# Two stages of a graph transformer: token pass on ScalarE with shorter routing, expert tiles sorted by choice

## The chip, the cores and the metric

One core of one Trainium2 chip runs the whole program. The metric is device microseconds of one execution. The core has five engines with queues of their own, which wait for each other only by semaphores: TensorE (PE), VectorE (DVE), ScalarE (ACT), GpSimd (POOL) and SyncE (SP), which here only starts DMAs.

## The reference, cut to what matters

Two layers of a graph network (6250 nodes, 200000 edges, 256 channels, f32), each with a graph convolution, a linear attention and a feed-forward part. Only the last part, a mixture of 8 experts with the two best per token, is touched:

```python
xn = _layernorm(x)                       # x here: [6250, 256]
x = x + _L1_gnn_ref(xn, ...) + _L1_mix_ref(xn, ...)
x = x + _L1_ffn_ref(_layernorm(x), ...)  # below, t = _layernorm(x)
logits = t @ router_w.T; probs = softmax(logits)
rw, re = top_k(probs, 2); rw = rw / max(rw.sum(-1), 1e-12)
out = t
for e in range(8):                       # combine: rw at the two chosen experts, else 0
    h = gelu(t @ w1[e] + b1[e]); y = h @ w2[e] + b2[e]
    out = out + combine[:, e:e+1] * y
```

So the result is x + t + the two weighed expert rows of each token.

## The kernel before, in words

The nodes lie in 49 tiles of 128 rows (the last has 106). Seven earlier stages end with `acc` (128 x 49 x 256 in SBUF), which holds x times the node's degree, and `rdeg`, one over the degree. Each stage ends in a barrier (`phase_end`, L551): every engine drains and waits for the other four. The order of work inside a stage is written out by hand, the same loop on each engine with its own offsets; nothing plans it. The two last stages are those of the change.

**Token pass** (49 tiles, unrolled, `deep()`, L626: step u works on tiles u, u-1, u-2, u-3). ACT copies `acc` times `rdeg` into `c_x3` (L1166, three buffers). DVE takes mean and variance (L1884 to L1888), POOL the power -0.5 (L929), DVE then normalizes into a row of a ring of 20, `x4` (L1879), and adds both into `acc` (L1881), which SP writes to the output (L817). PE transposes `x4` (L1949, a helper), ACT copies that out of PSUM (L1162), PE multiplies with the router weights (L2369), DVE copies the 8 logits (L1891).

Routing is done per batch of `RB` = 5 tiles, on DVE, in seven parts (`route`, L1787 to L1844), spread over the steps after the batch: softmax over 8 (ACT has the exp, L1169), the best and second best with ties to the lower expert, the sum of picks so far, then, from a rank that PE counts with a triangular matrix (`ranks`, L2347), each token's two rows in a table `xs_d` in HBM. The table has a region for each half of the tokens (tiles 0 to 24, 25 to 48) and in it one for each expert. POOL scatters each token row (256 values, its number, the code of its first expert and two weights, 260 words) to both places (L922), two indirect DMAs a tile. After each half, `tables` (L1846) lists the table's tiles (57 for each half, `NST` = 114) with their expert; SP fills the unused ends with zero rows (L810) and, before the first output write, the spare tiles (L804, 18 DMAs, behind the loads of the expert weights, L796 to L799).

**Expert pass** (`expert_tiles`, L523: bodies of `SPB` = 6 tiles, one body written out and then a hardware loop; at each body's start every engine loads the tiles' rows or experts into registers, `windows`, L575). Tiles of the two halves alternate. SP loads a tile into one of three buffers `s_x` (L833), when PE has transposed and DVE has weighed the tile three before. PE transposes (L1949), DVE copies (L1932), PE makes the hidden layer (L2402) with weights that ACT copies to a fixed place (L1192), ACT adds the bias with the gelu (L1182), PE makes the output (L2411), DVE adds the bias (L1910) and multiplies with the weight (L1914). DVE has worked out that weight and the token number in three small instructions (`weigh`, L1916 to L1922), since a tile may hold first and second choices. POOL adds the rows to the output by an indirect DMA that adds in HBM (L948). It waits until the one of two tiles before, of the same half, has landed (L946): both may hold the same token.

Of the kernel before, what the change touches and what calls it, by code (L numbers as in the profile page):

```python
# [19 lines left out]
I32 = mybir.dt.int32  # L20
# [35 lines left out]
RB = 5  # L56
NBT = -(-NT // RB)
XR = 4 * RB
XW = C + 4
HT = 25  # L60
HB = HT // RB
CAPT = HT + 1
NSH = (2 * HT * P + NE * (P - 1)) // P
NST = 2 * NSH
SPB = 6
SPARE = NSH - -(-2 * (N - HT * P) // P)
# [4 lines left out]
def build(nc, x, src, dst, etype, gnn0_w, gnn0_root, gnn0_bias, mix_wqkv, mix_wq_t, mix_wproj, mix_bproj,  # L71
# [5 lines left out]
    with ctx:  # L77
# [11 lines left out]
        for steps in (  # L89
# [8 lines left out]
                "c_x3 c_st c_ag c_var c_rstd c_xn c_x4_t c_x4t c_x34 c_r c_r_mm"):  # L98
# [37 lines left out]
        for lane, first, count_, then_ in (  # L136
                ("early_0", "ct_oh", 2 * NT * CPT, "s_t_mm"), ("early_1", "ct_mm", NT * CPT, "s_xt"), ("early_2", "g0_toh", NPR + 3, "s_h_mm"),
                ("early_3", "g0_look_mm", NPR + 2, "s_h"), ("early_4", "g0_wsel", NPR + 1, "s_y_mm"), ("early_5", "g0_wgt", NPR + 1, "s_y"),
                ("early_6", "edges_in", 48, "s_out"), ("early_7", "w0_in", 16 * 9, "w_moe_in"), ("early_8", "gate_w", 4, "s_t"),
                ("early_9", "gate_w_mm", 2, "s_wt"), ("early_a", "gate_b", 1, "r_sel"), ("early_b", "kmax", 1, "r_pos"),  # L140
                ("early_c", "kmax_mm", 1, "r_rank_mm"), ("early_d", "negmax", 1, "r_tiles"), ("early_e", "zerob", 1, "r_count_mm")):
            take_turns(lane, first, count_)
            take_turns(lane, then_, 0)
        for step_ in ("g0", "g1"):
            for h in range(RS):
                take_turns(f"rows{h}", f"{step_}_rows{h}", 16 * GRP * len(range(h, G, RS)))

# [26 lines left out]
        acc = sb("acc", [P, NT, C])  # L174
# [256 lines left out]
        pick = [ar.take(NT * 8).rearrange("p (t e) -> p t e", e=8) for _ in range(2)]  # L431
        picked = ar.take(NT * 8, BF16).rearrange("p (t e) -> p t e", e=8)
        seen = ar.take((NBT + 1) * 8, BF16).rearrange("p (b e) -> p b e", e=8)
        seen_f = ar.take(8)
        r_all = [ar.take(RB * 8).rearrange("p (t e) -> p t e", e=8) for _ in range(3)]
        r_each = [ar.take(RB) for _ in range(6)]
        desc8 = ar.take(8)
        base8 = ar.take(16)
        upto8 = ar.take(64).rearrange("p (e j) -> p e j", j=8)
        r_nt = ar.take(8)  # L440
        r_nti = ar.take(8, I32)
        r_ct = ar.take(8)
        r_jump = ar.take(8)
        r_past = ar.take(NSH * 8, FP32, 1).rearrange("p (i e) -> p i e", e=8)
        r_row = ar.take(NSH, FP32, 1)
        r_code = ar.take(NST, FP32, 1)
        code = ar.take(NST)
        tok_i = ar.take(NT, I32)
        r_exp8 = ar.take(64).rearrange("p (e j) -> p e j", j=8)
        posf = ar.take(NT * 2).rearrange("p (t k) -> p t k", k=2)  # L450
# [19 lines left out]
        c_x3 = [ar.take(C) for _ in range(3)]  # L470
        c_x4t = [ar.take(C) for _ in range(2)]
        c_stats = [ar.take(6) for _ in range(2)]
        c_mv = [ar.take(2) for _ in range(2)]
        c_veps = [ar.take(1) for _ in range(2)]
        c_rstd = [ar.take(1) for _ in range(2)]
# [8 lines left out]
        x4_at = ar.at  # L484
        x4_all = ar.take(XR * XW).rearrange("p (t c) -> p t c", c=XW)
        x4_toks = x4_all.bitcast(I32)
        x4 = [x4_all[:, i, 0:C] for i in range(XR)]
        ar = Arena(x4_at)
        s_x = [ar.take(XW) for _ in range(3)]
        s_t = [ar.take(C) for _ in range(3)]  # L490
        s_y = [ar.take(C) for _ in range(3)]
        s_tok = [ar.take(1, I32) for _ in range(SPB)]
        s_wt = [ar.take(2) for _ in range(SPB)]
        ar = Arena(after_c)
        assert ar.at <= after_norm0
        s_xt = [ar.take(C) for _ in range(3)]
        s_h = [[ar.take(P) for _ in range(KC)] for _ in range(3)]
        s_w1 = [ar.take(KC * C) for _ in range(3)]
        assert ar.at < after_norm0
# [23 lines left out]
        def expert_tiles(eng):  # L523

            yield 0
            with eng.Fori(1, NST // SPB) as i:
                yield i
# [155 lines left out]

        heads = lambda v, h=8: v.rearrange("p (h g) -> p h g", h=h)
# [4 lines left out]
        def _(sp):  # L689
# [111 lines left out]
            for half in range(2):  # L801
                for j in range(SPARE):
                    first = (half * RH + NE * CAPT + j) * P
                    sp.dma_start(xs_d[first:first + P, :], zero_t).then_inc(sem("x4_zero"), 16)  # L804

            def zero_rest(half):

                sp.wait_ge(*upto("r_tiles", half + 1))
                for row in windows(sp, NE * half, NE, zero_row, (REG - 1) * P):
                    sp.dma_start(xs_d[bass.ds(row, P), :], zero_t).then_inc(sem("x4_zero"), 16)  # L810

            for t in range(NT):
                if t == HT + RB:
                    zero_rest(0)
                sp.wait_ge(*upto("c_x34", t + 1))
                r = rows_of(t)
                sp.dma_start(out[t * P:t * P + r, :], acc[0:r, t, :]).then_inc(sem("s_out"), 16)  # L817
            zero_rest(1)
            sp.wait_ge(*upto("x4_zero", 16 * 2 * (SPARE + NE)))
            sp.wait_ge(*upto("s_out", 16 * NT))  # L820
            if phase_end(sp):
                return

            for i in expert_tiles(sp):
                at_ = windows(sp, i * SPB, SPB, tile_row, REG - 1)
                for h in range(SPB):
                    q = i * SPB + h
                    if due(q - 2):
                        sp.wait_ge(*upto("s_t_mm", q - 2))
                        alone(sp)  # L830
                        sp.wait_ge(*upto("s_wt", 3 * (q - 2)))
                        alone(sp)
# [1634 lines left out]
```

## Time and profile before

| | us |
|---|---|
| median of 3 runs (5553.68 to 5557.56) | 5553.94 |
| profiled execution, its own time | 5558.98 |
| its span | 5557.2 |
| token pass | 5048.6 to 5265.0 of the span |
| expert pass | 5265.0 to 5557.2 |

The page counts, for the whole span, PE 4077.2 us busy (73%), POOL 3419.5 (62%), DVE 2681.1 (48%), ACT 1575.7 (28%). A timeline row has the start and the length of an instruction, engine, line, operation and what it writes and reads; in brackets stand the idle time before it and what ended that. A chain is followed back from the last instruction; "issue" in it is time in which the engine waited for nothing that the profile shows, and an engine with q (POOLq) is its sequencer. Landing is the time from the start of a DMA's issue to its arrival.

### The profile page before, as it was taken

Reading aid. Unit: us, or ns where it says so; the run is one execution under the profiler, and the core shown is the slowest. Engines: PE = TensorE matmul, PEld = TensorE weight load, DVE = VectorE, ACT = ScalarE, POOL = GpSimd, SP = SyncE. Lnnn points to the kernel's source line nnn. Section 1 sums busy time; section 2 is a strip of 40 time slices with the busy share of each in tenths; the row PEclk is TensorE's granted clock in tenths of the full one; section 3 lists DMA queues with packets and bytes.
Section 4 is the critical chain, followed back from the end, with each engine's and each line's share of the span. In section 5 each row is a group of like instructions: output and inputs, shape, how many; then the busy total and the mean of one; then the engine's idle time right before and its main releaser. Section 6 shows DMA issues by size and latency. Waiting matters only on the chain. (4 is left out here: it accounts for less than half of the span.)

```text
span 5557.2 us, 96583 instructions
## 1 busy us (share of the span) xinstructions
PE 4077.2 (73%) x18597; PEld 2915.6 (52%) x18600; DVE 2681.1 (48%) x8840; ACT 1575.7 (28%) x3752; POOL 3419.5 (62%) x3615
## 2 busy tenths in 40 slices
PE   4999777777777777775989667677766666665388
PEld 2555455566655555554557444445544444444276
DVE  6888655556556566665974222222211111115666
ACT  0222111111100000000323444545544444442144
POOL 0111477777777777775101677777777777775566
PEclk8999889889898899987999899999888888886599
DMA  2333344555555555554215433333333333334365
GB/s 78 131 124 132 125 139 140 140 141 142 144 148 159 160 159 159 163 152 117 82 66 162 121 112 112 113 112 113 112 112 113 113 114 113 113 106 141 106 105 90
DMA packets 400009, 692.10 MB, mean 125 GB/s; under 512 B 96784, under 2 KB 276544, under 8 KB 392948
## 3 DMA queue, kind: packets, MB, share of 16 engines
q0 software_dynamic: 171648, 436.03, 28.7%
q10 hardware_dynamic: 135244, 125.67, 7.6%
q1 hardware_dynamic: 93032, 129.42, 7.3%
q8 instruction: 34, 0.56, 0.0%
q14 instruction: 51, 0.42, 0.0%
HBM read 559.68 MB, written 131.64 MB: 124 GB/s over the span
## 5 line engine op out<-in xcount | busy, mean ns | idle before, releaser
L2067 PE MATMUL bank<-arena 128*128 x7040 | 2047.9, 444 | 1089.5 <-SPq L512 882.4
L2067 PEld LDWEIGHTS bank<-arena 128*128 128x128 f32 x7040 | 1480.5, 219 | 1528.4 <-issue 1309.4
L679 POOL DMA_INDIRECT arena<-y_table,arena x1564 | 1492.6, 954 | 486.3 <-issue 463.1
L679 POOL DMA_INDIRECT arena<-z_table,arena x1564 | 1479.0, 946 | 492.3 <-issue 471.2
L1431 DVE TENSOR_TENSOR acc<-acc,bank 128x256 f32 x880 | 367.4, 417 | 1230.0 <-PE bank L2067 1212.6
L1117 ACT ACTIVATE arena<-iota,dl_t 128x128 f32<-128x128 f32 x1768 | 558.6, 387 | 276.3 <-PE bank L2329 274.1
L1475 DVE TENSOR_SCALAR arena<-iota,dl_t,arena 128x128 f32<-128x128 f32 x1764 | 501.2, 361 | 61.0 <-DVE arena L1470 33.2
L1121 ACT ACTIVATE arena<-arena,ones 128x512 f32<-128x512 f32 x442 | 318.9, 722 | 308.5 <-PE bank L2067 271.1
L878 POOL TENSOR_TENSOR arena<-arena,mhalf 128x1 f32<-128x1 f32 x49 | 50.2, 1025 | 515.3 <-DVE arena L1351 515.3
L2033 PE MATMUL bank<-arena 128*128 128x512 f32 x784 | 359.5, 613 | 8.4 <-issue 8.3
L1446 DVE TENSOR_SCALAR arena<-arena,node_at 128x512 bf16<-128x512 uint16 x443 | 166.2, 375 | 306.9 <-DMA arena<-dst_rows 296.4
L1355 DVE TENSOR_TENSOR arena<-iota,dl_t 128x512 bf16<-128x512 f32 x441 | 302.4, 686 | 6.3
L948 POOL DMA_INDIRECT out_x<-arena x114 | 176.6, 1549 | 125.3 <-DVE arena L1914 50.2
L1949 PE MATMUL bank<-ident,arena 128*128 128x128 f32 x718 | 159.9, 308 | 119.8 <-DVE arena L1879 61.8
L2033 PEld LDWEIGHTS bank<-arena 128*128 128x128 f32 x784 | 148.7, 195 | 180.9 <-issue 180.9
L1355 DVE TENSOR_TENSOR arena<-iota,typ_t 128x32 bf16<-128x32 f32 x884 | 176.0, 199 | 107.2 <-issue 99.5
L969 ACT ACTIVATE arena<-bank 128x512 f32<-128x512 f32 x196 | 117.1, 597 | 373.2 <-PE bank L2033 373.2
L2076 PEld LDWEIGHTS bank<-rc,arena 128*128 128x128 bf16 x1768 | 112.6, 102 | 156.7 <-issue 106.5
L1461 DVE TENSOR_TENSOR arena<-arena,bank 128x96 f32<-128x96 bf16 x441 | 109.3, 248 | 163.6 <-PE bank L2076 107.8
L1949 PEld LDWEIGHTS bank<-ident,arena 128*128 128x128 f32 x718 | 91.7, 152 | 183.0 <-DVE arena L1879 60.6
L1037 ACT ACTIVATE arena<-bank 128x256 f32<-128x256 f32 x49 | 18.8, 384 | 523.6 <-PE bank L2142 523.6
L899 POOL TENSOR_TENSOR arena<-arena,mhalf 128x1 f32<-128x1 f32 x49 | 26.9, 549 | 222.5 <-DVE arena L1351 222.5
(401 smaller groups left out, 5115.0 us busy)
## 6 DMA issues: line engine op xcount, KB each, us to landing
arena<-dst_rows ACTq DMA_DIRECT2D x444, 128.0 KB
y_table<-arena SPq DMA_DIRECT2D x49, 1024.0 KB, 4.3
arena<-xn_t ACTq DMA_DIRECT2D x196, 128.0 KB
arena<-y_table,arena POOLq DMA_INDIRECT x1564
arena<-z_table,arena POOLq DMA_INDIRECT x1564
arena<-xn_by_expert SPq DMA_DIRECT2D x114, 130.0 KB, 2.4
xn_t<-arena ACTq DMA_DIRECT2D x98, 128.0 KB, 2.6
slice_weights_t<-arena ACTq DMA_DIRECT2D x49, 256.0 KB, 2.0
```

Of the source, the lines that this page charges most:

```text
L679: pool.indirect_dma_start(out=ring[:, at_:at_ + C], out_offset=None, in_=table, in_offset=bass.IndirectOffsetOnAxis(ap=idx_s[:, k:k + 1], ...
L948: pool.indirect_dma_start(out=out[:, :], out_offset=bass.IndirectOffsetOnAxis(ap=s_tok[h][:, 0:1], axis=0), in_=s_y[h % 3], in_offset=None ...
L969: act.activation(ysb[s_][:, 512 * b_:512 * b_ + 512], bank[b_][:, :], ACT.Copy).then_inc(sem("n0_y_act"), 1)
L1117: act.activation(sq[:, j, :], iota[:, :], ACT.Square, scale=-1.0, bias=span(dl_t, g * GRP + j, 1)).then_inc(sem("g1_sq"), 1)
L1121: act.activation(oh[h], sq, ACT.Relu, scale=-1.0, bias=ones[:, 0:1]).then_inc(sem("g1_oh"), 1)
L1355: return dve.tensor_tensor(v, iota[:, 0:wide].unsqueeze(1).broadcast_to([P, GRP, wide]), span(values, g * GRP, GRP).unsqueeze(2).broadcast ...
L1431: dve.tensor_tensor(at(acc, w), at(acc, w), bank[h % 2][:, 0:C], ALU.add).then_inc(sem(pre + "_add"), 1)
L1446: dve.tensor_scalar(oht[h], drow[h], col(node_at, g), None, ALU.is_equal).then_inc(sem("g0_oh"), 1)
L1475: dve.tensor_scalar(woh[b_][:, j, :], iota[:, :], span(dl_t, g * GRP + j, 1), wgt[b_][:, j:j + 1], ALU.is_equal, ALU.mult).then_inc(sem("g ...
L1949: last = pe.transpose(dst_[:, P * k:P * k + P], src_[:, P * k:P * k + P], ident[:, :])
L2033: last = mm(bank[b_][:, :], xnt[s_][:, P * k:P * k + P], w_all[:, k, 512 * b_:512 * b_ + 512], start=k == 0, stop=k == KC - 1)
L2067: last = mm(bank[h % 2][:, 0:C], lhs[:, j, :], rows_, start=j == 0, stop=j == GRP - 1)
```

## The change

Token pass. ACT no longer makes `c_x3`. DVE takes the statistics of `acc` itself and works out three numbers per row from them, in three small instructions, and ACT makes both results from `acc` by scale and bias: the pass-through row `c_x34` (four buffers, which SP writes out; ACT waits for the write of four tiles before) and, in place, the normalized row. ACT also copies the logits. Rows of `acc` are 259 words, so that the token number and the two weights lie beside the row and POOL scatters from there; the ring of 20 is gone. Routing goes in seven batches (8, 8, 8, 8, 8, 6, 3) without the softmax: the best logit, the next, and one exp of their difference. Both picks are ranked at once, each choice as 8 columns of 16. In a batch's turn POOL scatters one tile a step, choice 0 and choice 1 behind each other, from step 17 on.

Expert pass. The table's two regions are the choices and no longer the halves: 56 tiles of first choices, then 56 of second ones (`NST` = 112), in bodies of 8. There is no barrier between the stages. SP begins when all first-choice scatters have landed. Four buffers stand in place of three, eight for `s_x`, which holds a tile until its rows have been added to the output. `weigh` is gone. POOL waits for landings only between the two choices. The number of the loop bodies is 14, two of them written out.

```diff
-RB = 5
-HT = 25
-NSH = (2 * HT * P + NE * (P - 1)) // P
+BATCH = (8, 8, 8, 8, 8, 6, 3)
+NSH = (N + NE * (P - 1)) // P
-SPB = 6
+SPB = 8
+HALF = NSH // SPB
@@ ACT, token pass
-                    act.activation(c_x3[t % 3], acc[:, t, :], ACT.Copy, scale=rdeg[:, t:t + 1]).then_inc(sem("c_x3"), 1)
+            for (_, _, ta, tb, tc), u in first_tiles():
+                if ta is not None:
+                    act.wait_ge(*upto("c_small", 3 * (ta + 1)))
+                    if due(ta - 3):
+                        act.wait_ge(*upto(f"s_out{ta % 4}", 16 * (ta // 4)))
+                    act.activation(c_x34[ta % 4], acc[:, ta, :], ACT.Identity, scale=c_scale[:, ta, 2:3], bias=c_scale[:, ta, 1:2]).then_inc(sem("c_x34"), 1)
+                    act.wait_ge(*upto("c_x34", ta + 1))
+                    act.activation(acc[:, ta, :], acc[:, ta, :], ACT.Identity, scale=c_scale[:, ta, 0:1], bias=c_scale[:, ta, 1:2]).then_inc(sem("c_x4"), 1)
+                if tb is not None:
...
+                    act.activation(c_x4t[tb % 2], bank[4 + tb % 2][:, 0:C], ACT.Copy).then_inc(sem("c_x4t"), 1)
+                if tc is not None:
+                    act.wait_ge(*upto("c_r_mm", tc + 1))
+                    act.activation(logits[:, tc, :], bank[6 + tc % 2][:, 0:8], ACT.Copy).then_inc(sem("c_r"), 1)
@@ DVE, token pass: parts of a batch in steps first + size + 5 to + 8
-                    dve.tensor_scalar(x4[t_ % XR], c_x3[t_ % 3], c_mv[s_][:, 0:1], c_rstd[s_], ALU.subtract, ALU.mult).then_inc(sem("c_xn"), 1)
-                    dve.tensor_tensor(at(acc, t_), c_x3[t_ % 3], x4[t_ % XR], ALU.add).then_inc(sem("c_x34"), 1)
+                    dve.tensor_tensor(c_scale[:, ta, 0:1], r, rdeg[:, ta:ta + 1], ALU.mult).then_inc(sem("c_small"), 1)
+                    dve.tensor_scalar(c_scale[:, ta, 1:2], c_mv[:, ta, 0:1], r, nrdeg[:, ta:ta + 1], ALU.mult, ALU.mult).then_inc(sem("c_small"), 1)
+                    dve.tensor_scalar(c_scale[:, ta, 2:3], r, rdeg[:, ta:ta + 1], rdeg[:, ta:ta + 1], ALU.mult, ALU.add).then_inc(sem("c_small"), 1)
@@ POOL, token pass
+                for b_ in range(NBT):
+                    if u == BFIRST[b_] + BATCH[b_] + 9:
+                        waiting += range(BFIRST[b_], BFIRST[b_] + BATCH[b_])
+                if waiting:
+                    give(waiting.pop(0))
...
-            if phase_end(pool):
-                return
@@ POOL, expert pass
-                    if due(q - 1):
-                        earlier = (h + 1) % 3
-                        pool.wait_ge(*upto(f"s_yout{earlier}", 16 * ((q - 2 - earlier) // 3 + 1)))
-                        alone(pool)
+            for q in range(NSH):
+                pool.wait_ge(*upto("s_y", q + 1))
+                add_out(q % SPB)
+            for j in range(4):
+                pool.wait_ge(*upto(f"s_yout{j}", 16 * NSH // 4))
+            with pool.Fori(HALF, 2 * HALF) as i:
@@ SP
+            sp.wait_ge(*upto("r_tiles", 3))
+            zero_rest(0)
+            sp.wait_ge(*upto("x4_zero0", 16 * (SPARE + NE)))
+            sp.wait_ge(*upto("x4_out0", 16 * NT))
+            for i, k in expert_tiles(sp):
...
-                    if due(q - 2):
-                        sp.wait_ge(*upto("s_t_mm", q - 2))
-                        sp.wait_ge(*upto("s_wt", 3 * (q - 2)))
-                    sp.dma_start(s_x[h % 3], xs_d[bass.ds(at_[h] * P, P), :]).then_inc(sem(f"s_in{h % 3}"), 16)
+                    if due(i):
+                        sp.wait_ge(*upto(f"s_yout{h % 4}", 16 * (2 * i + h // 4 - 1)))
+                    sp.dma_start(s_x[h], xs_d[bass.ds(at_[h] * P, P), :]).then_inc(sem(f"s_in{h}"), 16)
+                if isinstance(i, int) and i == 0:
+                    zero_rest(1)
@@ DVE, expert pass: the weight is read from the row (k: the choice)
+                if due(q - 3):
+                    dve.wait_ge(*upto(f"s_yout{h % 4}", 16 * ((q - h % 4) // 4)))
+                dve.tensor_scalar(s_y[h % 4], s_t[h % 4], s_x[h][:, C + 1 + k:C + 2 + k], None, ALU.mult).then_inc(sem("s_y"), 1)
-            def weigh(q, h):
```

## Rows read from the trace of the kernel before

**Rows 1.** By windows: busy us (xcount) of PE, PEld, DVE, ACT, POOL, clock, DMA share, GB/s.
```profile
5048.60:5265.00 216.40, 84.05 (x355) 64.09 (x355) 152.51 (x676) 41.00 (x109) 128.74 (x150) 0.50 0.41 135
5265.00:5557.20 292.20, 248.69 (x1596) 206.45 (x1596) 181.78 (x684) 132.07 (x343) 176.58 (x114) 0.97 0.59 96
```

**Rows 2.** Timeline of DVE, token pass, the same step five tiles apart: start us, us.
```profile
5204.12 0.41 DVE L1879 TENSOR_SCALAR arena<-arena 128x256 f32<-128x256 f32 x1
...
5221.96 0.41 DVE L1879 TENSOR_SCALAR arena<-arena 128x256 f32<-128x256 f32 x1
```

**Rows 3.** Timeline of POOL where it never waits, rsqrt to rsqrt.
```profile
5195.77 0.57 POOL L929 TENSOR_TENSOR arena<-arena,mhalf 128x1 f32<-128x1 f32 x1
...
5198.98 0.59 POOL L929 TENSOR_TENSOR arena<-arena,mhalf 128x1 f32<-128x1 f32 x1
```

**Rows 4.** Chain that ended last, end of the token pass: start us, us, what.
```profile
5246.04 0.96 POOL xn_by_expert L922
...
5247.31 1.57 POOL xn_by_expert L922
...
5250.73 6.12 issue
5256.85 8.08 POOLq L554
...
5265.87 2.10 DMA arena<-xn_by_expert
5268.02 1.21 PE bank L1949 x4
```

**Rows 5.** Timeline of PE, hidden matmuls, expert pass.
```profile
5274.73 1.06 PE L2402 MATMUL bank<-arena 128*128 128x128 f32 x8
...
5276.71 1.06 PE L2402 MATMUL bank<-arena 128*128 128x128 f32 x8
...
5412.34 1.11 PE L2402 MATMUL bank<-arena 128*128 128x128 f32 x8
...
5415.28 1.15 PE L2402 MATMUL bank<-arena 128*128 128x128 f32 x8 [0.58 <-DVE arena L1932]
...
5543.83 1.13 PE L2402 MATMUL bank<-arena 128*128 128x128 f32 x8
```

**Rows 6.** Timeline of POOL, expert pass.
```profile
5407.65 1.55 POOL L948 DMA_INDIRECT out_x<-arena  x1 [0.61 <-issue]
...
5412.33 1.55 POOL L948 DMA_INDIRECT out_x<-arena  x1 [0.82 <-DMA out_x<-arena]
```

**Rows 7.** Waits of the SP queue, expert pass: us in total, times, longest.
```profile
SPq L512 <- DVE arena L1922: 155.5, 93, 4.2
```

**Rows 8.** Groups by line, token pass: busy us, mean ns, idle before.
```profile
L1166 ACT ACTIVATE arena<-acc,rdeg 128x256 f32<-128x256 f32 x49 | 24.3, 498 | 7.5 <-DVEq L554 7.5
...
L1884 DVE BATCH_NORM_STATS2 arena<-arena 128x6 f32<-128x256 f32 x49 | 20.5, 419 | 0.0
...
L1810 DVE TENSOR_TENSOR arena<-arena 128x40 f32<-128x40 f32 x18 | 3.6, 200 | 0.6
```

**Rows 9.** Timeline of ACT and PE, one tile of the token pass.
```profile
5175.23 0.69 PE L1949 MATMUL bank<-ident,arena 128*128 128x128 f32 x2
...
5175.96 0.38 ACT L1162 ACTIVATE arena<-bank 128x256 f32<-128x256 f32 x1 [1.53 <-PE bank L1949]
...
5176.60 0.99 PE L2369 MATMUL bank<-arena 128*128 128x8 f32 x4 [0.68 <-DVE arena L1891]
```

**Rows 10.** SP's timeline and the landing of L804, start of the token pass.
```profile
5057.55 10.76 SPq L804 DMA_DIRECT2D xn_by_expert<-arena  x18
...
DMA to landing us min/median/max: 6.6/8.3/9.1
```

**Rows 11.** Landing of L922's scatters: the last tile's first one, and all.
```profile
DMA to landing us min/median/max: 5.0/5.0/5.0
...
DMA to landing us min/median/max: 2.4/2.6/7.6
```

More of the change, by code:

```diff
@@ L430, in build @@
         logits = ar.take(NT * 8).rearrange("p (t e) -> p t e", e=8)
[L431 to L436, printed above, removed]
+        pick = ar.take(NT * 16, BF16).rearrange("p (t k e) -> p t k e", k=2, e=8)
@@ L800, in _ @@
             sp.wait_ge(*upto("zero_t", 3))
-            for half in range(2):
+            for k in range(2):
                 for j in range(SPARE):
[L803 to L810, printed above, removed]
+                    first = (k * RH + NE * CAPT + j) * P
+                    sp.dma_start(xs_d[first:first + P, :], zero_t).then_inc(sem(f"x4_zero{k}"), 16)
@@ L926, in _, with give @@
-            for _, (t, s, n), _, (td, sd, nd) in deep():
+                pool.indirect_dma_start(
+                    out=xs_d[:, :], out_offset=bass.IndirectOffsetOnAxis(ap=pos[0:r, t, k:k + 1], axis=0),
+                    in_=acc_rows[0:r, t, :], in_offset=None).then_inc(sem(f"x4_out{k}"), 16)
+            def give(t):
+                if t in BFIRST:
+                    pool.wait_ge(*upto("r_pos", BFIRST.index(t) + 1))
+                scatter(t, 0)
+                scatter(t, 1)
+            given, waiting = 0, []
@@ new lines, in _, with add_out @@
+            for t in range(given, NT):
+                give(t)
+            def add_out(h):
+                pool.indirect_dma_start(
+                    out=out[:, :], out_offset=bass.IndirectOffsetOnAxis(ap=s_x[h].bitcast(I32)[:, C:C + 1], axis=0),
+                    in_=s_y[h % 4], in_offset=None, bounds_check=N - 1, oob_is_err=False,
+                    compute_op=ALU.add).then_inc(sem(f"s_yout{h % 4}"), 16)
+            for j in range(4):
+                pool.wait_ge(*upto(f"s_out{j}", 16 * len(range(j, NT, 4))))
@@ L1898, in _ @@
-            for part in range(1, 7):
-                route(NBT - 1, part)
-            tables(1)
-            dve.wait_ge(*upto("r_code_mm", 1))
-            dve.tensor_copy(code, bank[6][:, 0:NST]).then_inc(sem("r_code"), 1)
-            dve.wait_ge(*upto("r_code", 1))
-            if phase_end(dve):
-                return
-            def expert_out(q, h, ex):
+                chain(dve.tensor_scalar(r_past, r_ct, pcol[:, 0:1], None, ALU.is_le))
+                chain(dve.tensor_reduce(r_row[:, 0, :], kv(r_past), AX, ALU.add))
@@ new lines, in _ @@
+                for b_ in range(NBT - 1):
+                    if u == BFIRST[b_] + BATCH[b_] + 7:
+                        ranks(b_)
+            ranks(NBT - 1)
+            mm(bank[2][:, 0:16], ones_b[:, :], seen[:, NBT, :], start=True, stop=True).then_inc(sem("r_count_mm"), 1)
+            pe.wait_ge(*upto("r_row", 1))
+            for v in range(2):
+                for k in range(2):
+                    last = mm(bank[2][0:1, 64 + 128 * v + 64 * k:64 + 128 * v + 64 * k + 64], r_row[:, v, k:k + 1], ident[:, 0:64], start=True, stop=True)
```

521 lines of the change are left out of this document (246 added, 275 removed).

## The prediction

> **What bounds the kernel now.** I read the profile from the outside in. The page first: no engine is busy over the whole span, so the share of busy time decides nothing, and the change touches only the last two stages. The windows of those two [rows 1] give the token pass 216.4 us (5048.6 to 5265.0) and the expert pass 292.2 us. The reader is to see two different machines: in the token pass DVE is busiest (152.5 us), TensorE's granted clock is 0.50 (the 1.2 GHz level) and nobody is full; in the expert pass PE has 248.7 of 292.2 us and runs at 0.97 (near 2.4 GHz). The 5048.6 us before them (gathers paced by POOL) run the same instructions, and I take them at no change.
>
> Token pass, in the timelines. DVE repeats every 17.84 us for five tiles, 3.57 us a tile [rows 2]; some 34 routing instructions lie in it, one per 0.23 us. POOL, when it never waits, needs 3.21 us for one tile: one rsqrt and two scatters [rows 3]; without the rsqrt it issues a scatter each 1.27 us (5246.04 to 5247.31 in [rows 4]). POOL is thus only 0.4 us a tile behind DVE, and its last scatters are on the chain: from 5250.73 the chain [rows 4] holds 6.12 us of waiting for the last landing and 8.08 us of POOL's drain before the barrier, then 0.94 us on SP, a load of 2.10 us and the first transpose at 5268.02.
>
> Expert pass. PE starts tile 2's hidden matmuls at 5274.73 and the last tile's (113) at 5543.83 [rows 5]: 269.1 us for 111 tiles, 2.42 us each. But the two starts at 5274.73 and 5276.71 are 1.98 us apart, so PE alone could do it in 1.98. What holds it: POOL waits until the scatter of two tiles before has landed. Tile q's at 5407.65 lets q+2 go at 5412.33 [rows 6]: 4.68 us for two tiles, 2.34 each. The second is SP, which waits 155.5 us for DVE's weighing (L1922) before it may refill one of three row buffers [rows 7]; PE then waits for the load. The third is a body's start, where the engines load registers: 5412.34 to 5415.28, 2.94 us in place of 1.98 [rows 5].
>
> **The change, part by part.**
>
> *DVE in the token pass.* Three small instructions replace the two 128x256 ones. Per tile: statistics 0.42 [rows 8] and five small ones, each at most the 0.20 of the narrow row in [rows 8]: 1.45 us. Routing is 19 instructions per batch of 8; the old ones have 0.20 us at 40 columns [rows 8], and 64 or 128 columns add 0.03 to 0.1, so 5.1 us per batch, 0.64 a tile. DVE: 2.1 us a tile in place of 3.57, 72 us less over 49 tiles. This isn't what the pass gets.
>
> *ACT and PE.* ACT now scales twice, two passes of 0.5 us [rows 8] a tile, beside the copy of 0.38 and a small one of 0.2: 1.6 to 1.9 us. The loop between both is longer: copy ends 5176.34, router matmuls 5176.60 to 5177.59, transposes 0.69, copy 0.42 [rows 9]: 2.36 us a step. It was hidden behind DVE's 3.57 and sets the pace now until POOL takes over.
>
> *An added wait.* The pass-through row goes into one of four buffers, and ACT's fifth must wait until the first has been written out. SP issues that write behind the weights and the zero tiles: 18 of them took 10.76 us from 5057.55 [rows 10]; 14 remain, so it goes out at 5066.0. Zero tiles landed 6.6 to 9.1 us after issue there [rows 10]; I take 7.5, so ACT stands until 5073.5 (it would come there at about 5063). Queued behind are its own copies for the router, so PE's router matmuls, so DVE's first routing. From 5073.5: six steps of 2.36 until the logits of tile 7, 5087.7; the exp of step 14 at 5095; ranks on PE 5097.5; positions 5098.3; DVE's tile 17 and POOL's rsqrt, then the first scatter at 5100.4. If the write lands at once, it is 5091.
>
> *POOL sets the rest.* Steps 17 to 48 carry a rsqrt and a tile's two scatters: 32 x 3.15 (a little under the 3.21 of [rows 3], since DVE's large instructions beside it are gone) = 100.8, from 5099.8 to 5200.6. Then 16 tiles x 2.53 = 40.5: the last tile's first scatter starts at 5241.1, against 5247.31 now [rows 4]. DVE's tables are done about 16 us after POOL's last rsqrt, under these 43 us of scatters, and with them the zero tiles.
>
> *No barrier.* SP starts when the choice-0 scatters have landed. The last tile's first scatter landed 5.0 us after its start, where the median is 2.6 [rows 11]. I keep the 5.0: it comes with this tile of 106 rows, which doesn't change. 5241.1 + 5.0 = 5246.1; SP 0.94, load 2.15: first transpose 5249.2 [rows 4] in place of 5268.0, 18.8 us earlier. POOL's drain of 8.08 is gone, and so is the wait for the second scatter (5256.85 against 5252.3).
>
> Here a rule is weighed. The row shows 5.0 and 7.6 us for the two scatters of 106 rows. 
>
> *Expert pass.* Two tiles fewer (112). POOL waits no more inside a choice, since no token stands twice in one; at 1.55 us [rows 6] and the 0.3 between two scatters [rows 4] it could do 1.85 a tile. SP has eight row buffers, refilled when the scatter of 8 tiles ago has landed, some 6 us after that tile's matmuls and 6 us before need: hidden. The weighing instructions go from DVE. Left is PE: 1.98 a tile and, once per body of 8 tiles, the register loads: 0.96 us for 6 values [rows 5], 1.3 for 8. (8 x 1.98 + 1.3) / 8 = 2.15. Bounds: 1.98, if all loads hide, and 2.42, today's. Head: 5268.02 to 5274.73, 6.7 us (gelu table, slow clock) stays. Then 109 x 2.15 = 234.4. At the choice boundary POOL waits once for all landings (some 3 us) with four output buffers before DVE; it catches up at 1.85; I add 1.0 for that and the extra body. Tail: 5543.83 to 5557.2 is 13.4, less about 1 for the last landing wait.
>
> *Sum.* 5249.2 + 6.7 + 234.4 + 1.0 + 12.4 = 5503.7 against a span of 5557.2: 53.5 us less, 18.8 before the first transpose, 34.7 behind it (two tiles 4.8, pace 29.4, ends 0.4). The profiled execution took 5558.98 us (1.8 around its span), the median is 5553.94; I take the difference off the median: 5500.4.
>
> *At nothing.* The accumulator's rows grow from 256 to 259 words: same bytes for each instruction; its users in the gathers (L1431, 0.42 us) lie under POOL's pace. Between 0 and 0.02 us on some 1100 instructions, of which few are on a path: 0 to 5 us either way. Table code: hidden under the scatters.
>
> **Rivals.**
> A, old pace: the expert pass stays at 2.42, since PE's waits at 5415.28 name DVE [rows 5], not POOL. For it: ACT and DVE both stand behind register loads. Against it: 4.68 us for two tiles is the measured pace itself. Then 109 x 0.27 more: 5530.
> B, the out write lands early: ACT does not stand; 9 us less, 5491. Against it the 6.6 us minimum.
> C, the feed: POOL's next rsqrt is queued behind two scatters, and DVE, ACT and PE wait for it in turn; if a step costs 3.9 instead of 3.15, 32 x 0.75 = 24 more: 5524. Against it: DVE may run two tiles ahead.
> D, slower: unthrottled, three or more adding scatters and the loads share the DMA engines, and landing grows. DVE may not write output q before scatter q-4 landed, so the pace is (landing + 0.6) / 4: today's 4.68 hides, and it decides from 8.0 us on. The change is paid back at a pace of 2.15 + 53.5/109 = 2.64, a landing of 10.0. At 11 us: 2.9, so 5500 + 82 = 5582. For it: the expert pass has a DMA share of 0.59 at 96 GB/s [rows 1], so at 2.15 it is near 0.67, and these shares hold read and write. Against it: 16 queues at 0.67 leave a third free.
> The page "DMA: Bandwidth & Descriptors", section "Latency and other measured facts", of the Trainium skill gives 0.2 us of HBM access and 2 us at high load; a read and a write each 1.8 longer make an estimate of 8.3 us, short of 10, and the time would be 5508. No run yet shows it.
> E, the change not doing what it says: SP's or DVE's side of a tile still waits for landings, so that the throttle is only moved; that ends as A.
>
> **How the numbers follow.** Forecast 0.55 (own range 5488 to 5515); A with E 0.16; B 0.13; C 0.09; D 0.07. Most of D is past the old time. The range 5482 to 5532 leaves out D, the end of C and part of B with a pace below 2.05. Within 0.2% (11 us, about what a measurement of this kernel tells from no change) needs A and C together or a mild D: 0.04. Slower 0.05, faster 0.91. Predicted: 5500.
>
> **What would show it.** First scatter near 5100, with ACT idle before its fifth scaling for a DMA of the output; POOL steps of 3.1 to 3.2 and then 2.53; first expert transpose near 5249, no drain before it; hidden matmuls 1.98 apart within a body and about 3.3 over its start; POOL waiting for DVE in place of landings. Wrong: a pace of 2.4, DVE waiting for landings (D), or a difference ahead of 5048.

## The result and the profile after

The changed kernel takes 5500.72 us (median of 4 runs, 5498.1 to 5501.51), against 5554.23 for the kernel before in the same job: a ratio of 0.9904, 95% interval 0.9892 to 0.9917. A second job gave 5500.89. The profiled execution took 5500.90 us, its span is 5499.1.

The two stages by windows, the columns as in [rows 1]:

```profile
5047.00:5245.30 198.30, 82.53 (x366) 61.58 (x366) 93.89 (x463) 78.64 (x206) 125.87 (x150) 0.50 0.44 141
5245.30:5499.00 253.70, 228.96 (x1568) 206.39 (x1568) 131.94 (x336) 128.23 (x335) 173.75 (x112) 0.97 0.68 112
```

The cut is put at the first expert transpose. Before, this was at 5268.02 [rows 4], so the token side went from 219.4 us (from 5048.6) to 198.3, and the expert side from 289.2 to 253.7. DVE fell from 152.5 to 93.9 us, ACT doubled, and POOL's busy time is nearly what it was (128.7 and 125.9): it was the engine 0.4 us a tile behind DVE and now, once it scatters, sets the step.

ACT's timeline (start us, us) at its fifth tile, and POOL's first steps with scatters, rsqrt to rsqrt, which answer to [rows 3]:

```profile
5073.08 0.60 ACT L1191 ACTIVATE arena<-acc,arena 128x256 f32<-128x256 f32 x1 [16.39 <-DMA out_x<-arena]
```

```profile
5097.06 1.06 POOL L937 DMA_INDIRECT xn_by_expert<-acc,arena  x1 [0.18 <-issue]
5098.43 0.97 POOL L937 DMA_INDIRECT xn_by_expert<-acc,arena  x1 [0.30 <-issue]
5099.42 0.57 POOL L952 TENSOR_TENSOR arena<-arena,mhalf 128x1 f32<-128x1 f32 x1
5100.18 1.04 POOL L937 DMA_INDIRECT xn_by_expert<-acc,arena  x1 [0.19 <-issue]
5101.52 0.96 POOL L937 DMA_INDIRECT xn_by_expert<-acc,arena  x1 [0.30 <-issue]
5102.51 0.57 POOL L952 TENSOR_TENSOR arena<-arena,mhalf 128x1 f32<-128x1 f32 x1
```

ACT stands 16.4 us for a write of the output, and from 5097 POOL's rows have no idle time other than issue: 3.09 us a step (5099.42 to 5102.51). The chain at the end of the token pass, which answers to [rows 4]; 6.12 of waiting and 8.08 of drain have become one landing:

```profile
5235.77 6.15 DMA xn_by_expert<-acc,arena
...
5242.00 0.53 SPq L591
...
5242.71 2.59 DMA arena<-xn_by_expert
...
5245.35 0.71 PE bank L1960 x2
```

PE's hidden matmuls (L2411), which answer to [rows 5]: tile 2, the last two of a body and the first of the next, and the last tile:

```profile
5252.07 1.05 PE L2411 MATMUL bank<-arena 128*128 128x128 f32 x8
...
5259.98 1.06 PE L2411 MATMUL bank<-arena 128*128 128x128 f32 x8
5261.96 1.06 PE L2411 MATMUL bank<-arena 128*128 128x128 f32 x8
5264.76 1.15 PE L2411 MATMUL bank<-arena 128*128 128x128 f32 x8 [0.66 <-ACT arena L1225]
...
5483.01 1.05 PE L2411 MATMUL bank<-arena 128*128 128x128 f32 x8
```

Inside a body tiles are 1.98 us apart, over this body's start 2.80 (2.8 to 3.2 over most). Tile 2 to tile 111 is 230.9 us, 2.12 a tile, where [rows 5] give 2.42. POOL's waits in the expert pass (total us, times, longest), of the kernel before and of the changed one:

```profile
POOL out_x L948 <- DVE arena L1914: 50.2, 17, 25.8
POOL out_x L948 <- DMA out_x<-arena: 43.4, 43, 1.6
POOL out_x L948 <- issue: 31.7, 54, 1.3
```

```profile
POOL out_x L964 <- issue: 47.3, 99, 2.7
POOL out_x L964 <- DVE arena L1934: 30.1, 13, 14.7
```

The waits for landings are gone. The prediction expected POOL to wait for DVE in their place; mostly it doesn't, 99 of its 112 waits are short ones named issue.

### The profile page after: what moved, and what is told of

Same layout as the page of the kernel before. It is cut to its first block, busy times and chain, and to the rows that moved or that the text cites. A ratio compares the mean times of both kernels' runs of the same rounds, so it can differ in the third digit from the quotient of the medians.

```text
span 5499.1 us, 95070 instructions
## 1 busy us (share of the span) xinstructions
PE 4061.2 (74%) x18582; PEld 2919.9 (53%) x18583; DVE 2572.8 (47%) x8279; ACT 1609.5 (29%) x3841; POOL 3414.2 (62%) x3613
## 4 chain that ended last, share of the span: by engine, by line
POOL 47%; issue 24%; PE 20%; DMA 4%; DVE 2%; SPq 1%; POOLq 1%; ACTq 0%; ACT 0%; DVEq 0%
POOL arena L693 45%; PE bank L2044 6%; DMA arena<-y_table,arena 3%; POOL xn_by_expert L937 2%; PE bank L2222 2%; PE bank L2272 2%; PE bank L2213 2%; PE bank L2411 1%; PE bank L2027 1%; PE bank L2420 1%; PE bank L1960 1%; PE bank L2059 1%; PE bank L2284 1%; ACTq L591 0%; PE bank L2203 0%
## 5 line engine op out<-in xcount | busy, mean ns | idle before, releaser
L1066 ACT ACTIVATE arena<-bank 128x256 f32<-128x256 f32 x49 | 18.8, 384 | 535.6 <-PE bank L2153 520.3
L1960 PE MATMUL bank<-ident,arena 128*128 128x128 f32 x616 | 122.3, 281 | 53.4 <-DMA arena<-xn_by_expert 39.5
```

What stands on the lines that cost most here:

```text
L1960: last = pe.transpose(dst_[:, P * k:P * k + P], src_[:, P * k:P * k + P], ident[:, :])
```

## The experiments

The start of the token pass wanders between executions (5040 to 5057 us), since the gathers before it do. So beside the medians this table cuts each profiled execution at the same five places: start of the token pass (POOL's first instruction), first scatter, last scatter, the first and the last tile's hidden matmuls, end of the span. Only the stretches are compared. The changed kernel's two traces differ by 1.0 us to the first scatter and by 0.1 or less in the rest; in kernels whose edit does not touch the expert pass, "to last hidden" goes up to 1.8 us over 236.4, so less than that is read as no change.

| kernel | median us | to first scatter | to last scatter | to first hidden | to last hidden | to the end | sum |
|---|---|---|---|---|---|---|---|
| before | 5554.23 | 33.0 | 167.5 | 20.1 | 274.5 | 13.4 | 508.5 |
| after | 5500.72 | 50.0 | 140.6 | 9.0 | 236.4 | 16.1 | 452.1 |
| after, second time | 5500.89 | 51.0 | 140.6 | 9.0 | 236.5 | 16.0 | 453.2 |
| e_zeros_late | 5491.22 | 41.2 | 140.6 | 9.0 | 236.5 | 16.1 | 443.4 |
| e_all_late | 5486.41 | 34.8 | 140.6 | 9.0 | 237.8 | 16.1 | 438.3 |
| e_barrier | 5506.18 | 49.3 | 140.6 | 15.6 | 237.5 | 16.0 | 459.0 |
| e_landing | 5531.82 | 49.9 | 140.6 | 9.0 | 268.4 | 20.4 | 488.3 |
| e_before_six | 5545.37 | 32.9 | 167.2 | 20.0 | 264.0 | 14.5 | 498.6 |
| e_dve_pad | 5498.70 | 50.4 | 141.3 | 9.0 | 238.2 | 16.1 | 455.0 |
| e_last_first | 5500.61 | 49.8 | 141.4 | 6.7 | 237.2 | 16.0 | 451.1 |

### What holds the start of the token pass

e_zeros_late moves these lines behind the 36th output write:

```diff
-            sp.wait_ge(*upto("zero_t", 3))
-            for k in range(2):
-                for j in range(SPARE):
-                    first = (k * RH + NE * CAPT + j) * P
-                    sp.dma_start(xs_d[first:first + P, :], zero_t).then_inc(sem(f"x4_zero{k}"), 16)
             for t in range(NT):
...
                 sp.dma_start(out[t * P:t * P + r, :], c_x34[t % 4][0:r, :]).then_inc(sem(f"s_out{t % 4}"), 16)
+                if t == 35:
...
```

> The changed kernel, with the 14 zero-row DMAs of SyncE moved from before the first output write to behind the 36th. Theory 1 (their issue, 7.4 us, keeps the first output write back, and with it ScalarE, which stood 16.4 us at its fifth tile): the first write issues at about 5056, ScalarE resumes about 7 us earlier, the first scatter comes at about 5090 in place of 5097, and the time is 5493 to 5494, -7. Theory 2 (the write lands late because 5 MB of expert weights lie ahead of it in the same queues): the write is issued earlier but lands only some 5 us earlier at most, since only the zero tiles' 1.8 MB are gone: -2 to -5. Theory 3 (GpSimd's later work hides the late start): 0.

5491.22, ratio to before 0.9888 (0.9871 to 0.9904). ACT's stand in the trace:

```profile
5066.40 0.60 ACT L1192 ACTIVATE arena<-acc,arena 128x256 f32<-128x256 f32 x1 [7.58 <-DMA out_x<-arena]
```

It fell from 16.4 to 7.6 us, the first scatter came 8.8 us earlier from the stage's start, and everything behind moved with it, all other stretches within 0.1 us (median -9.5). SP's first write goes out 7.6 us earlier in the stage (at 5057.93, where ACT resumes 8.5 us later, against 5063.40 and 9.7): theory 1 has 7.6 us of it, theory 2 the other 1.2.

e_all_late also takes the expert weights from ahead of the writes:

```diff
-            sp.dma_start(w1_sb, w1.rearrange("e (k p) n -> p e k n", p=P)).then_inc(sem("w_moe_in"), 16)
-            sp.dma_start(w2_sb, w2.rearrange("e (k p) n -> p e k n", p=P)).then_inc(sem("w_moe_in"), 16)
...
+                if 4 <= t < 20:
+                    e = (t - 4) % 8
+                    dst_, src_ = (w1_sb, w1) if t < 12 else (w2_sb, w2)
+                    sp.dma_start(dst_[:, e, :, :], src_[e].rearrange("(k p) n -> p k n", p=P)).then_inc(sem("w_moe_in"), 16)
```

> The changed kernel, with nothing ahead of the first output writes: the zero-row DMAs go behind the 36th write, the expert weights are loaded in 256 KB pieces, one behind each of the writes 5 to 20. If the work ahead of the first write is the whole cause of ScalarE's stand (16.4 us), the first scatter comes 15 to 16 us earlier, at about 5082, GpSimd keeps its step of 3.09 us, and the time is 5485, -16. If the weights only jam the later writes instead, ScalarE stands 5 to 8 us around tiles 9 to 24, and the gain is -8 to -11. If GpSimd hides the start, 0.

5486.41, ratio 0.9879 (0.9863 to 0.9896). The first scatter comes 34.8 us after the stage's start, 15.3 earlier than in the changed kernel, and ACT's waits up to the last scatter name no DMA any more:

```profile
ACT arena L1195 <- DVE arena L1913: 56.2, 32, 11.5
ACT arena L1229 <- issue: 9.6, 1, 9.6
ACT arena L1202 <- PE bank L1964: 8.2, 16, 1.6
ACT arena L1210 <- DVE arena L1861: 3.2, 1, 3.2
```

SP's rows show how the loads hold it. The load of the small first bias (`b1_c`), issued behind the two weight loads in the changed kernel and with nothing large just ahead of it in e_all_late:

```profile
5049.34 6.05 SPq L818 DMA_DIRECT2D arena<-in_b  x1
```

```profile
5058.38 0.43 SPq L821 DMA_DIRECT2D arena<-in_b  x1
```

So the stand was what lay ahead of the first write, 8.8 us of it the zero tiles and 6.5 the weights and biases, and nothing of it was hidden: POOL, once started, has no idle time in which to catch up. The first scatter of the changed kernel comes 17.0 us later in the stage than that of the kernel before (50.0 and 33.0 in the table); 15.3 of these are this stand, a price of the added wait. The median gains 14.3.

### The barrier

```diff
             sp.wait_ge(*upto("x4_out0", 16 * NT))
+            if phase_end(sp):
+                return
```

and the same on the other four engines, behind their token pass.

> The changed kernel with the barrier between the token pass and the expert pass put back on all five engines (SyncE's after its wait for the first-choice scatters). My theory: GpSimd's drain behind its back-to-back scatters takes about as long as before (14.2 us from the end of the last scatter to SyncE's release): first transpose at about 5256.8 in place of 5245.35, time 5512, +11.5. Rival (the drain only waits for the last landing, which SyncE waits for anyway): +2 to +4. Rival (the registers of the first body, read behind the barrier, cost more): +14.

5506.18, ratio 0.9913 (0.9896 to 0.9929): +5.5 on the median, +6.6 between last scatter and first hidden matmuls. My +11.5 was too much, the rival's +2 to +4 too little. The chain, from POOL's last scatter (5237.71) on:

```profile
5249.10 0.52 SPq L591
...
5249.80 2.19 DMA arena<-xn_by_expert
...
5252.04 0.70 PE bank L1969 x2
```

SP is released 9.8 us after that scatter's end (5239.26 to 5249.1). The scatter landed 7.3 us after its start, at 5245.0, so the drain outlasts the last landing by 4 us. In the kernel before POOL first waited 6.12 us for the landings and then drained for 8.08, 14.2 together: there the drain came behind the wait. The barrier alone costs 6.6 us; the other 4.5 of the 11.1 us between "last scatter" and "first hidden" (20.1 to 9.0) go with POOL's wait for all landings ahead of its drain, as far as these two traces tell.

### What sets the pace of the expert pass

e_landing gives POOL its old wait back, in both loops:

```diff
                 pool.wait_ge(*upto("s_y", q + 1))
+                if q > 1:
+                    pool.wait_ge(*upto(f"s_yout{(q - 2) % 4}", 16 * ((q - 2) // 4 + 1)))
                 add_out(q % SPB)
```

> The changed kernel, with GpSimd waiting in the expert pass, before each adding DMA, until the one of two tiles before has landed, as the kernel before did. Theory of the prediction (this wait set the old pace of 2.42 us a tile): the pace goes from 2.12 to 2.34 to 2.42, the time up by 24 to 33 us, less up to 4 us if the last drain gets short again: 5521 to 5534. Rival (the pace came from VectorE without the three small instructions and from rows loaded eight tiles ahead, while the landing wait was hidden): +0 to +5. Both in part: +8 to +18.

5531.82, ratio 0.9965 (0.9951 to 0.9979): +31.1. First to last hidden is 268.4 us for 111 tiles, 2.42 each. That is close to the 2.43 that the kernel before has by the same stretch (274.5 us, 113 tiles), although here there are eight row buffers and no weighing on DVE. POOL's waits, and two pieces of the chain, one landing each (start us, us):

```profile
POOL out_x L964 <- DMA out_x<-arena: 56.1, 41, 2.4
POOL out_x L964 <- DVE arena L1938: 36.5, 21, 14.7
```

```profile
5430.87 4.23 DMA out_x<-arena
...
5435.93 3.94 DMA out_x<-arena
```

From one scatter to the one two tiles later it is the landing, 3.9 to 4.2 us, and some 0.8 until POOL's next start; the median of two tiles is 4.80, 2.40 each. Landings are 59.2% of this kernel's chain between tile 2's and the last hidden matmuls. PE's own waits (25.4 us in 42 times) name the loads of rows, since SP refills a row buffer only when its tile has landed: the same limit seen from PE.

The counterpart starts from the kernel before and gives it six row buffers:

```diff
-                    if due(q - 2):
-                        sp.wait_ge(*upto("s_t_mm", q - 2))
+                    if due(q - 5):
+                        sp.wait_ge(*upto("s_t_mm", q - 5))
...
-                    sp.dma_start(s_x[h % 3], xs_d[bass.ds(at_[h] * P, P), :]).then_inc(sem(f"s_in{h % 3}"), 16)
+                    sp.dma_start(s_x[h], xs_d[bass.ds(at_[h] * P, P), :]).then_inc(sem(f"s_in{h}"), 16)
```

> The kernel before, with six buffers for the tile rows in the expert pass in place of three (SyncE waits for the tile five before rather than two before); GpSimd still waits for the landing of two tiles before. Theory of the prediction (the landing wait sets the pace): the pace stays 2.42 us a tile and the time 5549 to 5554, -4 to 0. Rival (SyncE's refill of three buffers, whose waits stand on the chain of before once a body, sets the pace): -20 to -30, 5525 to 5533. Both in part: -5 to -15.

5545.37 against 5554.39, ratio 0.9983 (0.9974 to 0.9993): -9. PE's waits in the expert pass, before, and with six buffers (first two rows of each):

```profile
PE bank L1949 <- DMA arena<-xn_by_expert: 35.7, 19, 27.0
PE bank L2402 <- DVE arena L1932: 14.2, 18, 1.3
```

```profile
PE bank L2404 <- DVE arena L1934: 17.7, 18, 1.3
PE bank L1951 <- DVE arena L1934: 8.0, 13, 0.9
```

Of the 35.7 us 27.0 are the stage's start; the other 18 waits for a load, 8.7 us, are about one per body. They are gone, and the pace falls from 2.43 to 2.34, which is 4.68 us for two tiles, the landing wait of [rows 6] by itself. The chain between tile 2's and the last hidden matmuls, before and with six buffers, says which limit ended last:

```profile
by line: PE bank L2402 20.3%; PE bank L2411 17.0%; DMA arena<-xn_by_expert 17.0%; issue 10.2%; DVEq L577 7.7%; DVE arena L1910 6.4%; PE bank L1949 4.8%; DVE arena L1932 3.9%; DVE arena L1919 3.0%; DMA out_x<-arena 1.7%; DVE arena L1922 1.5%
```

```profile
by line: DMA out_x<-arena 52.9%; issue 12.3%; PE bank L2404 11.9%; PE bank L2413 10.8%; PE bank L1951 2.4%; DVEq L579 2.3%; POOL out_x L950 1.6%; DVE arena L1934 1.2%; DVE arena L1912 1.0%; DVE arena L1916 0.7%; POOLq L950 0.4%; POOLq L948 
```

In the kernel before, the landings (`out_x`) have 1.7% of it and the loads of rows (`xn_by_expert`) 17.0%, with DVE's register loads (L577) and weighing ahead of them; with six buffers the landings have 52.9%. So both of the causes that I had named were there, but not in the order in which I had put them: the late loads and the bodies' starts set the old pace, and the landing wait was a floor 0.09 us a tile under it. Taking the loads away alone gives 10 us; putting the landing wait back alone takes 32. No run takes only the landing wait from the kernel before; by this chain it would have gained little as long as the loads were late.

### Does VectorE matter in the token pass?

```diff
+                    for _ in range(2):
+                        chain(dve.tensor_copy(s_y[t % 4], s_t[t % 4]))
```

> The changed kernel with two more 128x256 copies on VectorE in each of the 49 token steps, each waited for: some 0.4 to 0.5 us each, 40 to 49 us of VectorE's time. If GpSimd's two scatters and its power set the step (3.09 us), VectorE goes from 1.23 to about 2.2 us a step and stays under it: 0 to +4, the last from the steps before the first scatter (which follow PE and ScalarE at 2.0). Rival (VectorE's routing parts are on the path of the step): +15 to +40.

The copies took 0.3 us each (median 0.29), less than I had assumed. DVE's busy time in the 142 us behind the first scatter rises from 65.8 to 84.4 us (windows of the two kernels, busy PE, PEld, DVE, ACT, POOL):

```profile
5097.00:5239.00 142.00, 59.66 (x272) 44.53 (x270) 65.79 (x321) 53.58 (x145) 115.22 (x129) 0.50 0.39 129
```

```profile
5090.00:5232.00 142.00, 60.10 (x271) 44.38 (x270) 84.35 (x388) 54.10 (x146) 115.30 (x130) 0.50 0.38 129
```

First to last scatter is 141.3 in place of 140.6, the median 5498.70. Some 30 us of work on DVE cost at most 3 (sum 455.0 against 452.1 and 453.2): it isn't on the path.

### The last landing

e_last_first scatters tile 48, of 106 rows, before tiles 46 and 47:

```diff
+            for t in (NT - 1, NT - 3, NT - 2):
+                scatter(t, 0)
+                scatter(t, 1)
```

> The changed kernel with the last tile (106 rows) scattered before tiles 46 and 47, so that the last first-choice scatter has 128 rows. The 106-row scatter took 1.57 us to issue and landed 6.15 us after it, the 128-row ones landed after 2.6. If SyncE's first load waits for exactly that landing, it comes 3.0 to 3.5 us earlier and so does the end: 5497. If the landing was long only because it was the last of 98 in the queue, whichever tile it is: 0.

5500.61, no change that the medians can tell. In the trace the last first-choice scatter, now of 128 rows, lands after 3.82 us in place of 6.15:

```profile
5242.18 3.82 DMA xn_by_expert<-acc,arena
```

SP's first load comes 0.9 us earlier counted from the first scatter, since the last first-choice scatter itself is issued later (the 106-row scatters take 1.57 us to issue either way, and now both lie ahead of it). Neither of my two theories is right as it stands, and the landings of single scatters in this trace say why. The first one of 106 rows (5235.88), and the very last of all 98 (5243.45, 128 rows):

```profile
DMA to landing us min/median/max: 6.1/6.1/6.1
```

```profile
DMA to landing us min/median/max: 2.9/2.9/2.9
```

The 106-row scatter lands as late in front of others as it did at the end (6.15), and the last in the queue lands close to the median of 2.7. So the place at the queue's end costs little, and the 3.5 us over the median go with the 106 rows. But whatever is issued behind the two 106-row scatters lands late too, less so each time: after 4.8, 4.7, 3.82 and 2.9 us. That is why moving them two tiles forward gained so little; moving them further forward was not tried.

```profile
5252.50:5256.00 3.50, 0.00 (x0) 0.00 (x0) 0.00 (x0) 0.00 (x0) 0.00 (x0) 0.50 0.12 32
```

### Versions that beat both

If POOL's work is the bound, what counts is that PE can start before POOL has finished. e_defer lets the second choices wait:

```diff
                 scatter(t, 0)
-                scatter(t, 1)
...
+            later = list(range(0, NT))
+            for _ in range(14):
+                scatter(later.pop(0), 1)
             for q in range(NSH):
                 pool.wait_ge(*upto("s_y", q + 1))
                 add_out(q % SPB)
+                if later:
+                    scatter(later.pop(0), 1)
```

> The changed kernel, with GpSimd scattering only the first choices in the token pass; of the second ones 14 follow behind the last first-choice scatter, the other 35 one behind each of the first 35 adding DMAs. If GpSimd's work is the bound from the first scatter to the end of the first choices, the sum of it stays and only its idle time goes: first transpose at about 5195 (-50), then 35 tiles at 3.1 us and 21 at 2.0 us, second choices from about 5359 in place of 5374: 5486, -15. If the scatters' packets slow the tiles' loads or the adding DMAs: 5500, 0. If GpSimd is not the bound of the token pass: the first transpose moves under 10 us and the time rises by 30.

5482.50, ratio 0.9867 (0.9850 to 0.9883): -18; the stretches sum to 434.8 us, against 452.1. The first expert transpose comes at 5191.91, 53 us earlier. POOL's timeline while both are interleaved:

```profile
5208.83 0.98 POOL L937 DMA_INDIRECT xn_by_expert<-acc,arena  x1 [0.30 <-issue]
5210.11 1.57 POOL L965 DMA_INDIRECT out_x<-arena  x1 [0.30 <-issue]
5211.98 0.97 POOL L937 DMA_INDIRECT xn_by_expert<-acc,arena  x1 [0.30 <-DVE arena L1941]
```

No gap over 0.31 us from 5191.9 to the last scatter: 3.15 a tile, POOL is the bound until the second choices are out.

e_best_a joins e_all_late, e_defer (13 scatters first) and the order of e_last_first (for the first choices):

> Three findings together: nothing ahead of the first output writes (-15.3 from the start of the stage to the first scatter), second-choice scatters deferred (13 behind the last first choice, the others one behind each adding DMA), the last tile's first choice scattered before those of tiles 46 and 47. If they add, since each takes idle time away from the same busy GpSimd: 5482.5 - 15 - 2 = 5465. If the earlier start only makes GpSimd wait for VectorE's and PE's feed of 2.0 us a step, since without second choices it needs only 1.85: 5470 to 5475.

5472.21, ratio 0.9852 (0.9836 to 0.9868), sum 428.3: 29 under the changed kernel, but 7 short of the sum of the parts. One loss shows on ACT:

```profile
5137.99 0.60 ACT L1207 ACTIVATE arena<-acc,arena 128x256 f32<-128x256 f32 x1 [5.51 <-DMA out_x<-arena]
```

e_best_b only changes `BATCH = (4, 6, 8, 8, 8, 8, 4, 3)`:

> As the kernel before this one in the list, with eight routing batches (4, 6, 8, 8, 8, 8, 4, 3) in place of seven (8, 8, 8, 8, 8, 6, 3), so that the first scatter can come four steps earlier; GpSimd fills two steps that have no first choice with second ones. Four to five scatters of 1.27 us move ahead of the old start: -5 to -6 against it, 5459. If VectorE's one more batch of routing (5 us) shows: 0. If the first choices end no earlier, since their last batch sets that, and only the second ones are fewer: -4.

5469.02, ratio 0.9847 (0.9831 to 0.9864), sum 424.5; the intervals overlap, so against e_best_a only the trace speaks for it.

The last one, e_best_c, spreads the zero tiles:

```diff
-                if t == 35:
+                if 20 <= t < 20 + 2 * SPARE:
```

> The kernel of the last expectation (eight batches), with the 14 zero-row DMAs issued one behind each of the output writes 21 to 34 in place of all 14 behind the 36th. In the traces of the last two kernels ScalarE stood 5.5 and 6.6 us for an output write once, at 5138, and GpSimd 4.8 and 5.6 us for VectorE behind it. If those 14 DMAs in a row are the cause, as they were at the stage's start, the stand goes and with it some 5 us: 5464. If the stand comes from something else: 5469, 0.

The stand is gone (ACT waits for no DMA from 5050 to 5190), and the sum is 416.7 us, 7.8 less. The median, 5471.26, does not show it: its job ran the kernel before at 5563.37, 8 to 11 us above the others. The ratio is the lowest of all, 0.9835 (0.9822 to 0.9849), but its interval overlaps that of e_best_b. By the trace the next bound is SyncE, which zeroes the regions' ends just before the first load:

```profile
5179.21 6.09 DMA xn_by_expert<-arena
...
5186.08 2.94 DMA arena<-xn_by_expert
```

## Why the prediction was right

It gave 5500 (5482 to 5532); the result is 5500.72. By its steps:

- **Before the first transpose.** Forecast -18.8, measured -21.1 (219.4 to 198.3). ACT's stand was right in place and end (5073.5; 5073.08), but two terms inside were off against each other: SP needed 7.4 us for its 14 zero tiles and issued the write at 5063.4, not 5066.0, and the write landed after 9.7 us, not 7.5. Rival B (9 us, the write lands at once) is out, and e_all_late shows that the true stake was 15.3 us, more than B's 9: I had let ACT come to its fifth tile at 5063, it was there at 5056.7.
- **ACT and PE's loop.** Forecast 2.36 us a step, measured 2.01 to 2.02 (copies start at 5095.30 and 5097.31), although ACT's passes take 0.60 us each and not 0.50: a pointer for both scale and bias. I took the row of a pass with one pointer [rows 8]. "ScalarE: Activation LUTs" of the Trainium skill, section "What ACT_TABLE_LOAD costs", has 186 ns and 0.833 ns an element with 93 ns for each pointer operand. From this page's figures 256 elements and two pointers make an estimate of 585 ns: the trace agrees with 600. That pass isn't in the loop. PE's timeline, router matmuls (L2379) and transposes (L1960):

```profile
5095.74 1.02 PE L2379 MATMUL bank<-arena 128*128 128x8 f32 x4 [0.47 <-ACT arena L1198]
5096.61 0.67 PE L1960 MATMUL bank<-ident,acc 128*128 128x128 f32 x2
5097.75 1.02 PE L2379 MATMUL bank<-arena 128*128 128x8 f32 x4 [0.47 <-ACT arena L1198]
```

ACT's copy ends at 5095.68, so the router matmuls begin 0.06 us behind it, where [rows 9] have 0.26 (there PE also waited for DVE's copy of the logits, which has gone to ACT), and the transposes begin 0.87 us behind their start and not 0.99.
- **POOL's steps.** Forecast 3.15 and 2.53, measured 3.09 and 2.53. First scatter 5100.4, measured 5097.06. Rival C (3.9 a step) is out: e_dve_pad shows that DVE has room.
- **No barrier.** Right that it goes, and e_barrier prices it alone at 6.6 us. The last landing took 6.15 us and not 5.0; e_last_first shows that it belongs to the 106 rows, as the prediction took it.
- **Expert pass.** Forecast -34.7, measured -35.4 (289.2 to 253.7). Head 6.7 as forecast. Pace 2.15, measured 2.12; the body's start costs 0.8 to 1.2 us (0.4 and 0.5 at two of 13) and not 1.3. But one step of the mechanism was off. The prediction put POOL's landing wait first under "what holds it" and gave the whole pace of 2.42 to it, and turned rival A down because 4.68 us for two tiles were "the measured pace itself". They are 2.34 a tile, not 2.42, and the chain of the kernel before has 1.7% of landings: its pace was set by the late loads and the bodies' starts, which the prediction listed second and third, 0.09 us above the floor that the landing wait makes. e_before_six lifts the first of them, 10 of the 38 us between 274.5 and 236.4. e_landing shows that the floor is real and that the new pace needs it gone. The change removes both, and so the sum didn't ask which of them came first. Rival A's forecast, a pace that stays, is out; that PE's waits named DVE was nevertheless the better hint at the old pace.
- **Rival D.** Neither POOL nor DVE waits for a landing inside a choice, so landings of the adding DMAs did not grow to 8 us; the trace of the changed kernel doesn't time them. Its starting point of 4.68 was no landing but two tiles: in e_landing the landing is 3.9 to 4.2.
- **Tail.** Forecast 12.4, measured 16.1: the one term that was wrong in sign. It went up by 2.7 rather than down by 1. From the last hidden matmuls to the end of the last adding DMA it did fall, from 8.8 to 7.4; what the forecast had at no change is the stretch behind that, POOL's drain, which rose from 4.5 to 8.7.

So the sum came out by terms that partly cancel: 2.3 us better before the first transpose, 4.5 better in the pace (230.9 us for 109 tiles and the boundary, against 235.4), 3.7 worse in the tail. That the medians differ by 53.5 us, which is the forecast to the tenth, is luck. The two stages themselves lost 56.5 us between the profiled executions, 3 more than forecast. Those executions differ by 58.1: 1.6 of it lie ahead of both stages, where nothing was forecast, and the one of before lay 4.7 us over its median.

## What to carry to other kernels

Before asking which engine a change relieves, ask which one is next and has no idle time: from that engine's first scatter on, each us by which it started late here was a us at the end, even if the cause is a DMA that only waits its turn behind loads needed some 190 us later. Issue first what somebody waits for soon, and spread bulk DMAs one per step. Where the bound engine's work has an order, move what the next stage does not need first behind that stage's start.

A wait for a landing two tiles back has a floor of its own: landing and restart over two, here (3.9 to 4.2 + 0.8) / 2. Before giving a pace to such a wait, compare the two numbers closely and look what the chain holds: 2.34 was the floor, 2.42 the pace, and the difference was another limit. It pays to sort the work so that the wait isn't needed, here by having no token twice in a run of tiles.

## What I had not expected

- From the end of POOL's last adding DMA to the end of the span it is 4.5 us in the kernel before and with six buffers, 8.7 in the changed kernel and all its first variants, also in e_landing, which waits for landings as the one before did, and 5.7 to 6.1 where second choices are deferred. POOL's drain lies in it. In the kernel before and the changed one no DMA packet is left from 0.9 us behind that end on, so it isn't the number of DMAs still under way; the cause stays open.
- An indirect DMA that adds takes 1.55 us to issue and one that writes 0.96, also when both alternate; one of 106 rows that writes takes 1.57. Between two that wait for nothing there are 0.30 us.
- A drain behind waited-for landings (6.1 + 8.1 us) costs more than the drain alone (9.8 from the last issue's end).
